# Turning normalized rows to channel-major: 32x32 VectorE turns and a trip through DRAM in place of TensorE and PSUM copies

## What was changed

In all jobs but the first four P jobs and the five MB jobs at the end, the 8 transposes and two PSUM copies of a chunk are replaced as follows. VectorE turns each 32x32 block of the normalized chunk within SBUF (two instructions of 128x512) into a buffer that shares its memory with `o_in`. SyncE then issues four DMAs that store this to DRAM with the blocks put where they belong, in runs of 32 f32 (128 bytes), and one DMA that loads the chunk back channel-major (512 KB each way). This happens 55 times: 12 P jobs, 16 MA jobs twice, 11 MB jobs. SyncE waits for the store before it issues the load. The offset tables have new entries for the store ("tr", "btr") and the load ("td", "btd"); k0 and k1 come one step later, u0 of T_P1 comes one step later.

The head norms, 4 matmuls of 16 output rows in two PSUM banks, become 4 matmuls that each write 32 rows of one bank side by side; the maximum is then taken once over 128 partitions, and the flag is worked out from one transposed row.

The diff, cut to its core:

```diff
-T_P = {"load": -10, "ln": 0, "t0": 8, "t1": 12, "u0": 14, "u1": 16, "u2": 18, "u3": 20, "v0": 22, "v1": 24, "n0": 27,
-       "n1": 29, "flag": 32, "store": 4}
-T_P0 = {"load": -10, "ln": 0, "t0": 6, "t1": 8, "u0": 14, "u1": 16, "u2": 18, "u3": 20, "v0": 22, "v1": 24, "n0": 27,
-        "n1": 29, "flag": 32, "store": 4}
-T_P1 = {"load": -10, "ln": 0, "t0": 8, "t1": 10, "u0": 13, "u1": 18, "u2": 20, "u3": 22, "v0": 24, "v1": 26, "n0": 29,
-        "n1": 31, "flag": 33, "store": 4}
-T_M = {"load": -10, "o0": 0, "o1": 2, "ln": 3, "t0": 12, "t1": 14, "diff": 13, "shift": 16, "k0": 18, "k1": 20, "r0": 26,
+T_P = {"load": -10, "ln": 0, "tr": 4, "td": 8, "u0": 14, "u1": 16, "u2": 18, "u3": 20, "v0": 22, "v1": 24, "n": 28,
+       "flag": 31, "store": 4}
+T_P0 = {"load": -10, "ln": 0, "t0": 6, "t1": 8, "u0": 14, "u1": 16, "u2": 18, "u3": 20, "v0": 22, "v1": 24, "n": 28,
+        "flag": 31, "store": 4}
+T_P1 = {"load": -10, "ln": 0, "tr": 4, "td": 8, "u0": 14, "u1": 18, "u2": 20, "u3": 22, "v0": 24, "v1": 26, "n": 30,
+        "flag": 33, "store": 4}
+T_M = {"load": -10, "o0": 0, "o1": 2, "ln": 3, "tr": 7, "td": 11, "diff": 15, "shift": 16, "k0": 19, "k1": 21, "r0": 26,
        "r1": 28, "f0": 30, "f1": 32, "out": 34}
-T_B = {"lnb": 32, "bt0": 40, "bt1": 46, "bk0": 48, "bk1": 50, "bv0": 52, "bv1": 54, "w": 55, "u": 57, "vt0": 59, "vt1": 61,
+T_B = {"lnb": 32, "btr": 37, "btd": 41, "bk0": 48, "bk1": 50, "bv0": 52, "bv1": 54, "w": 55, "u": 57, "vt0": 59, "vt1": 61,
        "len": 63, "keys": 69, "split": 91, "vb": 70, "low": 94, "store": 98}
 T_END = {"load": -10, "o0": 0, "o1": 2, "ln": 2, "t0": 9, "t1": 11, "diff": 10, "shift": 13, "k0": 16, "k1": 18, "r0": 20,
          "r1": 22, "f0": 25, "f1": 27, "out": 30}
-PE_PARTS = {"P": ("t0", "t1", "u0", "u1", "u2", "u3", "v0", "v1", "n0", "n1", "flag"),
+PE_PARTS = {"P": ("t0", "t1", "u0", "u1", "u2", "u3", "v0", "v1", "n", "flag"),
             "MB": ("o0", "o1", "t0", "t1", "k0", "k1", "r0", "r1", "f0", "f1")}
-PE_PARTS["MA"] = PE_PARTS["MB"] + ("bt0", "bt1", "bk0", "bk1", "bv0", "bv1", "vt0", "vt1")
+PE_PARTS["MA"] = PE_PARTS["MB"] + ("bk0", "bk1", "bv0", "bv1", "vt0", "vt1")
 OFFSETS = {"P": T_P, "MA": {**T_M, **T_B}, "MB": T_M}
...
+        xt_d = nc.dram_tensor("norm_chan", (2, D, CH), F32, kind="Internal").ap()
...
+        xt = o_in[:, :, :].rearrange("p k n -> p (k n)")
...
+        def stored_turn(n):
+            return s_xt_out[n % 2], 64 * (n // 2 + 1)
+
+        def turned(n):
+            return s_turned[n % 2], 16 * (n // 2 + 1)
...
+            def store_turn(n):
+                sp.wait_ge(s_xt, n + 1)
+                if n >= 2:
+                    sp.wait_ge(*turned(n - 2))
+                for i in range(4):
+                    dst = xt_d[n % 2].rearrange("(j c) (t i e) -> i c t j e", c=32, t=TB, i=4)[i]
+                    src = xt[32 * i:32 * (i + 1), :].rearrange("c (t j e) -> c t j e", t=TB, e=32)
+                    sp.dma_start(dst, src).then_inc(s_xt_out[n % 2], 16)
+
+            def load_turn(n, dst):
+                sp.wait_ge(*stored_turn(n))
+                sp.dma_start(dst, xt_d[n % 2].rearrange("(k p) n -> p k n", p=P)).then_inc(s_turned[n % 2], 16)
+
+            def load_channels(j, n):
+                users = [i for i in JOBS if i.kind != "MB" and i.at["chan"] == j.at["chan"] - 2]
+                for i in users:
+                    sp.wait_ge(s_part, i.at["v1" if i.kind == "P" else "bv1"].n + 1)
+                load_turn(n, xT[:, j.at["chan"] % 2, :, :])
...
+                    store_turn(j.at["ln_turn"])
+                    yield j.t0 + j.off["td"]
+                    load_channels(j, j.at["ln_turn"])
...
+                    load_turn(j.at["ln_turn"], xf[:, :, 1:CH + 1])
...
+                store_turn(j.at["lnb_turn"])
+                yield j.t0 + j.off["btd"]
+                load_channels(j, j.at["lnb_turn"])
...
+                before = [i.at[name + "_turn"] for slot, at, name in LN_ORDER for i in [JOBS[at]]
+                          if slot < j.t0 + j.off["load"] and name + "_turn" in i.at]
+                if before:
+                    sp.wait_ge(*stored_turn(before[-1]))
...
-                pool.wait_ge(*emptied(j.at["t0"]))
+                pool.wait_ge(*(turned(j.at["ln_turn"]) if "tr" in j.off else emptied(j.at["t0"])))
...
+                        if "tr" in j.off:
+                            pe.wait_ge(*turned(j.at["ln_turn"]))
+                        else:
+                            for kt in range(KT):
+                                pe.wait_ge(*emptied(j.at[f"t{kt}"]))
                         if j is JOBS[0]:
                             pe.wait_ge(s_wt, len(W_FIRST))
                         project_channels(j.at[f"u{i}"], WQ + i % 2, i // 2, src)
...
-                for side in range(2):
-                    if at == j.off[f"n{side}"]:
-                        part = j.at[f"n{side}"]
-                        if j is JOBS[0]:
-                            pe.wait_ge(s_const, 2)
-                        pe.wait_ge(s_sq, 4 * (j.at["p"] + 1))
-                        free_bank(part)
-                        for kt in range(KT):
-                            last = pe.matmul(ps[0:H, part.bank, :], head_sel[:, kt, :], squares[:, 2 * kt + side, :],
-                                             start=(kt == 0), stop=(kt == KT - 1))
-                        last.then_inc(s_part, 1)
+                if at == j.off["n"]:
+                    part = j.at["n"]
+                    if j is JOBS[0]:
+                        pe.wait_ge(s_const, 2)
+                    pe.wait_ge(s_sq, 4 * (j.at["p"] + 1))
+                    free_bank(part)
+                    for i in range(4):
+                        last = pe.matmul(ps[32 * i:32 * (i + 1), part.bank, :], head_sel[:, :],
+                                         squares[:, 2 * (i % 2) + i // 2, :], start=True, stop=True)
+                    last.then_inc(s_part, 1)
...
-                for kt in range(KT):
-                    if at == j.off[f"bt{kt}"]:
-                        pe.wait_ge(s_ln, j.at["lnb"] + 1)
-                        turn(j.at[f"bt{kt}"], xn, kt)
                 for w, name in ((BK, "bk"), (BV, "bv")):
                     for m in range(KT):
                         if at == j.off[f"{name}{m}"]:
-                            for kt in range(KT):
-                                pe.wait_ge(*emptied(j.at[f"bt{kt}"]))
+                            pe.wait_ge(*turned(j.at["lnb_turn"]))
                             project_channels(j.at[f"{name}{m}"], w, m, src)
...
+            def turn_blocks(j, name):
+                n = j.at[name + "_turn"]
+                dve.wait_ge(s_ln, j.at[name] + 1)
+                if n >= 1:
+                    dve.wait_ge(*stored_turn(n - 1))
+                rows = xn[:, :, :].rearrange("p t d -> p (t d)")
+                for h in range(2):
+                    last = nc.vector.transpose(xt[:, h * CH:(h + 1) * CH], rows[:, h * CH:(h + 1) * CH])
+                last.then_inc(s_xt, 1)
...
-                if j.b > 0:
-                    for kt in range(KT):
-                        yield j.t0 + j.off[f"t{kt}"]
-                        copy_out(j.at[f"t{kt}"], xT[:, j.at["chan"] % 2, kt, :])
+                if "tr" in j.off:
+                    turn_blocks(j, "ln")
...
                 normalize(j)
-                for kt in range(KT):
-                    yield j.t0 + j.off[f"t{kt}"]
-                    copy_out(j.at[f"t{kt}"], xf[:, kt, 1:CH + 1])
+                if "tr" in j.off:
+                    turn_blocks(j, "ln")
+                    yield j.t0 + j.off["diff"]
+                else:
+                    for kt in range(KT):
+                        yield j.t0 + j.off[f"t{kt}"]
+                        copy_out(j.at[f"t{kt}"], xf[:, kt, 1:CH + 1])
                 earlier = [i for i in JOBS if i.t0 < j.t0]
                 if f >= 1:
                     dve.wait_ge(s_part, [i for i in earlier if i.kind != "P"][-1].at["r1"].n + 1)
                 if any(i.kind == "P" for i in earlier):
-                    dve.wait_ge(s_part, [i for i in earlier if i.kind == "P"][-1].at["n1"].n + 1)
-                dve.wait_ge(*emptied(j.at["t1"]))
+                    dve.wait_ge(s_part, [i for i in earlier if i.kind == "P"][-1].at["n"].n + 1)
+                dve.wait_ge(*(turned(j.at["ln_turn"]) if "tr" in j.off else emptied(j.at["t1"])))
                 step(nc.vector.tensor_tensor(buf_a[:, 1, :], xf[:, 1, 1:CH + 1], xf[:, 1, 0:CH], ALU.subtract))
                 yield j.t0 + j.off["shift"]
...
                     return
                 normalize(j)
-                for kt in range(KT):
-                    yield j.t0 + j.off[f"bt{kt}"]
-                    copy_out(j.at[f"bt{kt}"], xT[:, j.at["chan"] % 2, kt, :])
+                turn_blocks(j, "lnb")
```

(67 more changed lines are left out.)

## The computation

```
q, k, v = [einsum('hkd,bsd->bhsk', w, layernorm(x)) for w in (q_w, k_w, v_w)]      # 16 heads of 16
x = x + einsum('hdv,bhsv->bsd', o_w, softmax(causal(q k^T / 4)) v)                  # attention A
def ffn(n):                                 # n = layernorm(x), prev = n one row earlier
    r = sigmoid((mu_r n + (1 - mu_r) prev) @ W_r.T)
    return r * (square(relu((mu_k n + (1 - mu_k) prev) @ W_k.T)) @ W_v.T)
x = x + ffn(layernorm(x))
k = decayed running sum over rows of (layernorm(x) @ W_k.T), each head's row normed and scaled
v = v_coef v + (1 - v_coef) v_next_row, with v = layernorm(x) @ W_v.T, normed and scaled
x = x + (softmax(causal(k_next_row k^T)) v, one row later) @ W_c.T                  # attention B
x = x + ffn(layernorm(x))
```

## The kernel as it stood

| | before |
|---|---|
| time, median of 3 runs | 3020.21 us (3017.73 to 3020.74) |
| profiled execution | 3015.46 us, span 3013.7 us |
| TensorE busy | 2863.4 us, 95% |
| ScalarE busy | 2234.5 us, 74% |
| VectorE busy | 1478.7 us, 49% |
| chain of waits, TensorE's share | 71% |
| DMA packets | 229,817, of them 33,221 under 512 B |
| q1, the DMA queue of nearly all transfers | 25.3% of 16 engines |
| VectorE, 128x512 f32: block turn (L1459); copy out of PSUM (L1184) | 712 ns; 691 ns |
| VectorE, an MA job's shift: subtraction (L1308); one update (L1314) | 693 ns; 752 ns |
| turns of normalized rows on TensorE | 512 transposes of 128x128 f32 |

### Profiler output for the unedited kernel

One profiled execution on the slowest core, in us unless ns is written; L12 is line 12 of the kernel. 1 busy time (PEld: TensorE's weight loads), 2 busy tenths in 40 slices (PEclk: granted clock), 3 DMA queues, 4 the chain that ended last, 5 costly groups with the idle time before them and its releaser, 6 DMA issues.

```text
span 3013.7 us, 99670 instructions
## 1 busy us (share of the span) xinstructions
PE 2863.4 (95%) x42980; PEld 1285.8 (43%) x42980; DVE 1478.7 (49%) x3571; ACT 2234.5 (74%) x2487; POOL 814.1 (27%) x1246
## 2 busy tenths in 40 slices
PE   6999999999999899998999999999999989999897
PEld 3444444444444344443444444444444434444343
DVE  5322346555555654445344434555655555523444
ACT  2799988777787477784778877778787856888472
POOL 4222223333333232221222222232333312321111
PEclk9999999999999799997999999999999989999898
DMA  5322322222321123222322223222222221222111
GB/s 137 105 83 81 90 57 81 67 73 68 86 73 53 51 71 103 79 73 67 91 78 77 87 88 93 64 78 66 65 74 77 68 63 52 75 73 81 41 61 41
DMA packets 229817, 225.24 MB, mean 75 GB/s; under 512 B 33221, under 2 KB 212933, under 8 KB 229320
## 3 DMA queue, kind: packets, MB, share of 16 engines
q1 hardware_dynamic: 228504, 217.47, 25.3%
q10 hardware_dynamic: 816, 0.79, 0.1%
HBM read 146.80 MB, written 71.32 MB: 72 GB/s over the span
## 4 chain that ended last, share of the span: by engine, by line
PE 71%; DVE 17%; issue 6%; ACT 4%; POOL 1%; SPq 0%; DMA 0%; DVEq 0%; ACTq 0%
PE ps L863 45%; PE ps L1083 23%; ACT probs L819 4%; DVE pmax L1413 3%; PE ps L875 2%; DVE xn L1178 2%; DVE nw_y L1160 1%; DVE ln_st L1166 1%; DVE nw_u L1158 1%; DVE nw_u L1156 1%; DVE x_buf L1294 1%; DVE o_blk L1459 1%; DVE k_blk L1392 1%; DVE nw_v L1368 1%; POOL probs L722 0%
## 5 line engine op out<-in xcount | busy, mean ns | idle before, releaser
L819 ACT ACTIVATE probs<-ps 128x1024 f32<-128x1024 f32 x2176 | 2085.6, 1060 | 482.0 <-PE ps L863 478.7
L863 PE MATMUL ps<-q_st,k_st 99*32 99x512 bf16 (+3 forms) x20480 | 1248.4, 348 | 20.2 <-DMA q_st<-m_part 17.1
L1083 PE MATMUL ps<-probs,v_st 128*17 128x512 f32 (+3 forms) x10240 | 1164.9, 531 | 16.9 <-POOL probs L722 9.6
L863 PEld LDWEIGHTS ps<-q_st,k_st 99*32 99x32 bf16 x20480 | 560.5, 96 | 789.2 <-issue 427.2
L722 POOL TENSOR_SCALAR_AFFINE_SELECT probs<-probs 128x256 f32<-128x256 f32 (+1 forms) x896 | 430.9, 498 | 1150.7 <-ACT probs L819 1138.3
L1083 PEld LDWEIGHTS ps<-probs,v_st 128*17 128x17 f32 x10240 | 290.7, 98 | 268.7 <-issue 56.3
L863 PE MATMUL ps<-xT,wT 128*32 128x512 f32 x2048 | 244.7, 594 | 0.0
L1459 DVE STREAM_TRANSPOSE o_blk<-ps 128x512 f32<-128x512 f32 x128 | 91.1, 712 | 269.5 <-PE ps L1083 269.3
L648 POOL TENSOR_TENSOR parts<-rest,parts 128x512 bf16<-128x512 f32 x96 | 121.0, 1260 | 316.6 <-DVE parts L1201 316.6
L1327 DVE SCALAR_TENSOR_TENSOR buf_v<-buf_v,ps 128x512 f32<-128x512 f32 x64 | 44.0, 687 | 273.1 <-PE ps L863 273.1
L1294 DVE TENSOR_TENSOR x_buf<-x_buf,ps 128x512 f32<-128x512 f32 x64 | 43.8, 684 | 226.3 <-PE ps L863 211.0
(11 more groups left out here) (139 smaller groups left out, 2158.6 us busy)
## 6 DMA issues: line engine op xcount, KB each, us to landing
part_a<-parts SPq DMA_DIRECT2D x192, 128.0 KB
x_buf<-in_L_attn_a_X SPq DMA_DIRECT2D x32, 512.0 KB, 4.4
q_st<-part_a SPq DMA_DIRECT2D x128, 128.0 KB
o_chan<-o_out SPq DMA_DIRECT2D x64, 256.0 KB, 2.4
o_in<-o_chan SPq DMA_DIRECT2D x64, 256.0 KB, 4.5
q_st<-part_b SPq DMA_DIRECT2D x128, 128.0 KB
k_st<-part_a SPq DMA_DIRECT2D x64, 192.0 KB, 2.9
part_b<-parts SPq DMA_DIRECT2D x96, 128.0 KB
```

The source lines that it names most:

```text
L819: nc.scalar.activation(probs[:, g % NP_BUF, :], ps[:, bk:bk + 2, :].rearrange("p a n -> p (a n)"), ACT.Exp, scale=SCALE[ATT[g // (NHG * NG ...
L863: last = pe.matmul(o[c:c + 32], kt[:, c:c + 32], q, **how)
L1083: last = pe.matmul(ps[32 * j:32 * j + VW, bank, q0:q0 + w], v_st[:, k % 2, kb, hg * HG + j, :], p, start=(kb == 0), stop=(kb >= TB * qc), ...
```

## Expected

TensorE, busy 95% of the span, was taken to bound the kernel. Transposes, idle time, head norms and new waiting summed as 3020 - 73 - 25 - 12 + 40 = 2950 us, range 2885 to 3050 us.

## Measured

New time over old: 1.144, so slower.

The changed kernel takes 3454.47 us (median of 4 runs, 3449.9 to 3456.43) against 3020.47 us: 434 us more, ratio 1.144 (95% interval 1.1425 to 1.1456).

The account below looks back on a forecast made before the run.

Parts of the forecast that it names:

- What bounds the kernel, and that TensorE's waits hold up everything behind them: TensorE bounds the kernel, busy 95% of the span; each wait for a job's input also holds up later attention steps.
- What goes: On TensorE, 440 of 512 transposes go: 72.8 us busy, perhaps 25 us idle; head norms save 12 us more.
- A trip of 10 to 12 us: Each chunk's round trip through DRAM: stores issue in 3 to 4 us, land at 5 to 7; load about 4.6 us.
- The room: Time for the trip before TensorE's first use: some 12 us before k0, P jobs about 11, MA's second turn 9 to 10.
- the other two rooms: Time for the trip in P jobs, about 11 us, and in the second turn of MA jobs, 9 to 10 us.
- 0.7 us of new waiting per turn, 40 us: At TensorE, the trip just fits or misses by a few microseconds: 0.7 us average wait per turn, 40 us in all.
- The strongest way to the other side: Stores of 128-byte pieces land after 9 or 10 us; TensorE waits some 3.5 us at 55 turns: 3100 us.

## Afterwards

### Why the prediction was wrong

Main cause: the turned chunk comes about 5 to 7 us after TensorE needs it, 55 times. The changed kernel took 3454.47 us; with all its turns, stores and loads left in and only the waiting for the load taken out (what uses a chunk then reads older data), it took 2958.41 us, 496 us less. Of that, 370 us were TensorE's idle time and 126 us the same matmuls taking longer, nearly all of it at the halved clock that follows a wait.

- *What bounds the kernel, and that TensorE's waits hold up everything behind them.* Right. With each chunk stored twice, each trip was 2.96 us longer and the kernel 160 us, 55 times 2.9 (one run).
- *What goes: 73 us of transposes, 25 us of idle time ahead of them, 12 us of head norms, 110 in all.* Too high; 62 us were to be had. The busy time of the transposes and of the head norms fell as said (84.7 to 14.0 and 18.8 to 6.4 us), but in the run without waiting the transposes' idle time fell by 13 us only (36.9 to 23.6), waits for masks grew by 19 us (9.6 to 28.2; why isn't shown), and TensorE's busy time, in which groups overlap, fell by 71.7 us. The kernel before with the new head norms alone took 3010.77 us, 10 us less.
- *A trip of 10 to 12 us.* Right: median 10.75 us over the 55 chunks. The 128-byte pieces didn't land late; a store of 128 KB landed in 2.9 us.
- *The room: some 12 us between the turn and k0 (the FFN's first products), 11 ahead of a P job's first projection, 9 to 10 in an MA job's second turn.* This is the step that failed. In the run without waiting the rooms were 3.5 us (5.7 less 2.2 for the shift, as the 12 were reckoned), 4.0 to 6.2, and 6.0 us. Two things made the 12 us too large. First, the pace: 19 steps were counted at the mean of 1.38 us, span over steps. That mean holds all the projections and setup that lie between steps; steps without such pieces take 0.90 to 0.93 us (ten exponentials in 9.29 us), and it is mostly these that lie between a turn and its use. From the first output matmul to k0 it was 22.2 us in the run without waiting (median of 16 MA jobs), not 26. Second, the row that was read as a job's start, output matmuls at 1029.98 us, was that job's second half; its first half ran at 992.16 us, before a long stretch of row maxima. Normalized rows are ready 15.9 us after the first half (median of the MA jobs in the kernel before), not 10.2. From the kernel before:

```profile
992.16 1.90 PE L863 MATMUL ps<-wT,o_in 128*32 128x256 f32 x32
...
1001.28 19.94 DVE L1413 TENSOR_REDUCE pmax<-ps 128x1 f32<-128x128 f32 x24 [3.77 <-DVEq L1441]
```

The prediction doesn't show the working of the other two rooms, but the pace alone makes such a count some 6 us too large. At 1.38 us a step, the 14 steps from a P job's start to its first projection come to 19.3 us and the 16 steps to the first use of the second turn to 22.1; in the run without waiting they took 13.1 us (the 8 P jobs of the last two batches) and 16.1.
- *0.7 us of new waiting per turn, 40 us.* This follows from the last point; it was 6.7 us of idle time per turn (370 / 55). With 7 steps more of room in the 12 P jobs alone, the kernel took 3361.5 us, 93 us less than the change.
- *No price was put on the clock.* At a P job's wait of 7.72 us the granted clock was 0.53 in the last 4 us of the wait, near 1.2 of 2.4 GHz, 0.62 in the 4 us of matmuls after it, and 1.00 in the 4 us behind those. Over the kernel the slower matmuls cost 2.3 us more per turn (126.2 / 55). The Trainium skill, "TensorE: Matmul & The Clock Gate", Part 1, says that the default is the halved clock and that activity lifts it; the trace agrees, with 0.62 going to 1.00 only after matmuls had run again.
- *The strongest way to the other side* was a store landing only after 9 to 10 us, to 3100 us. The waiting it described came, twice as long per turn, though the store was on time: the risk lay in the room and not in the trip.

The wait had two faces in the trace, the load ahead of the projections (157 us) and GpSimd's masks ahead of the products (245 us). With GpSimd freed of the load, the masks' wait fell to 11.6 us, k0's rose to 229.2, and the kernel took 3451.76 us (one run) against 3454.47: one cause under two names. What stays open is what room alone gives back in the MA and MB jobs of a kernel that leaves nothing out. With room added there too, the kernel took 3354.78 us, as the new offsets crowded VectorE and TensorE waited for other inputs.

### What to carry to other kernels

Work taken off the busiest engine is worth its busy time only if what replaces it arrives in the steps that are there: measure the room as the time from the input's being ready to the engine's reaching its first use, in the trace of that stretch, never as a number of steps times the mean step. Here a chunk's turn of some 3.7 us (eight transposes of 290 ns and two copies of 691 ns) became a trip of 10.7 us through DRAM, so what it turns has to be ready earlier by the difference, and an in-order engine that waits for it (here GpSimd ahead of masks) can hold up others before the consumer does. A row from one job stands for the rest only after a look at a second job.

### What the runs showed of the hardware that was not expected

Pieces of 128 bytes didn't make a store land late, though each byte in them took the DMA engines twice as long as in pieces of 2 KB. DMA issues of the changed kernel (KB each, median us from issue to landing), and its HBM line:

```profile
norm_chan<-o_in SPq DMA_DIRECT2D x220, 128.0 KB, 2.9
...
o_chan<-o_out SPq DMA_DIRECT2D x64, 256.0 KB, 3.0
...
xT<-norm_chan SPq DMA_DIRECT2D x28, 512.0 KB, 4.2
```

```profile
HBM read 175.64 MB, written 100.16 MB: 80 GB/s over the span
```

1,024 pieces of 128 bytes landed in 2.9 us, about as long as a store of twice the bytes in rows of 2 KB takes (3.0 us). In the trace's DMA packets a piece of 128 bytes took 12 ns on its engine and one of 2 KB took 96 ns (means), 8 times as long for 16 times the bytes. The packets rose from 229,817 to 473,578 and the busy share of the DMA queue q1 from 25.3% to 30.4%. HBM reads rose by 28.84 MB (from 146.80) and writes by 28.84 MB (from 71.32), each 55 times 512 KB. With each chunk stored twice, writes rose by another 28.83 MB (to 128.99) and reads stayed at 175.64. The Trainium skill, "DMA: Bandwidth & Descriptors", Specifications, gives 512 bytes as the least transfer for the full rate and says that below it the engine does a read-modify-write. The packet times agree with the first; the HBM counts show no reads beyond the 55 loads, and the landing times no delay at this load.
